# Attention probabilities normalised ahead of their transposition, instead of the attention output behind it

**Profiler page.** The page is one execution under the profiler, slowest core; times in us unless marked ns, Lnnn a source line. Parts: engine busy times, 40 slices in busy tenths (PEclk is TensorE's granted clock), DMA queues, the critical chain, the costliest instruction groups (busy, mean ns, idle before and its releaser), DMA issues. The chain is left out here.

```text
span 1605.9 us, 33926 instructions
## 1 busy us (share of the span) xinstructions
PE 1408.6 (88%) x12036; PEld 1265.0 (79%) x12036; DVE 988.0 (62%) x2337; ACT 902.3 (56%) x2314; POOL 495.3 (31%) x529
## 2 busy tenths in 40 slices
PE   1899999999999999972899999368999999649998
PEld 0678888888888888862799999268888888549997
DVE  5556666666666666663344444347888887566666
ACT  3355555555555555530888888257788888432222
POOL 4112222222222222222656655523333332130000
PEclk9999999999999999985899999679999999769999
DMA  5211111110101011001867663298887876141100
GB/s 164 96 37 37 41 41 42 37 42 30 44 31 44 28 41 42 7 6 31 299 225 245 229 230 123 83 169 151 150 151 150 151 146 113 52 150 42 52 11 21
DMA packets 100331, 151.85 MB, mean 95 GB/s; under 512 B 25942, under 2 KB 86942, under 8 KB 99878
## 3 DMA queue, kind: packets, MB, share of 16 engines
q1 hardware_dynamic: 96070, 143.11, 33.7%
q0 software_dynamic: 4096, 6.57, 1.5%
HBM read 124.24 MB, written 41.91 MB: 103 GB/s over the span
## 5 line engine op out<-in xcount | busy, mean ns | idle before, releaser
L972 ACT ACTIVATE a_probs<-a_ps_scores,a_minus_max 100x361 f32<-100x361 f32 x256 | 143.9, 562 | 186.7 <-DVE a_minus_max L1035 186.7
L1035 DVE TENSOR_REDUCE a_minus_max<-a_ps_scores 100x2 f32<-100x722 f32 x128 | 116.3, 909 | 107.1 <-PE a_ps_scores L850 106.2
L1612 DVE TENSOR_REDUCE a_minus_max<-a_ps_scores 100x1 f32<-100x361 f32 x256 | 133.7, 526 | 52.9 <-PE a_ps_scores L1432 52.3
L1542 ACT ACTIVATE a_probs<-a_ps_scores,a_minus_max 100x361 f32<-100x361 f32 x256 | 147.6, 577 | 31.4 <-DVE a_minus_max L1612 31.0
L1042 DVE COPY a_probsT<-a_ps_probsT 121x600 f32<-121x600 f32 x128 | 100.2, 783 | 94.8 <-PE a_ps_probsT L859 92.7
L859 PE MATMUL a_ps_probsT<-identity,a_probs 100*121 100x100 f32 x768 | 130.9, 280 | 0.9 <-DVE a_probsT L1042 0.8
L103 PE MATMUL a_ps_ring<-a_ctxT_hi,a_wk_hi 128*128 128x362 f32 x320 | 119.7, 374 | 12.1 <-PEq L91 5.4
L859 PEld LDWEIGHTS a_ps_probsT<-identity,a_probs 100*121 100x121 f32 x768 | 106.7, 184 | 25.1 <-issue 17.4
L1441 PE MATMUL a_ps_probsT<-identity,a_probs 100*121 100x100 f32 x768 | 121.2, 266 | 0.8 <-DVE a_probsT L1618 0.5
L1441 PEld LDWEIGHTS a_ps_probsT<-identity,a_probs 100*121 100x121 f32 x768 | 117.5, 187 | 3.8 <-issue 3.3
L103 PE MATMUL a_ps_ring<-a_wv_hi,a_ctxT_hi 128*121 128x512 f32 (+1 forms) x288 | 113.4, 394 | 0.7 <-DVE a_kT_lo L1632 0.3
(11 more groups left out here) (379 smaller groups left out, 4587.3 us busy)
## 6 DMA issues: line engine op xcount, KB each, us to landing
e_w_raw<-in_moe_w_dram SPq DMA_DIRECT2D x80, 512.0 KB, 6.6
a_keys_stacked<-keys_scratch SPq DMA_DIRECT2D x96, 181.0 KB
moe_x_scratch<-in_ctxT_dram SPq DMA_DIRECT2D x16, 1008.0 KB
a_ctx_raw<-in_ctxT_dram SPq DMA_DIRECT2D x33, 361.0 KB, 6.5
e_gate<-gates_scratch SPq DMA_DIRECT2D x4, 1600.0 KB, 6.8
keys_scratch<-a_kT_hi SPq DMA_DIRECT2D x16, 362.0 KB, 8.1
keys_scratch<-a_kT_lo SPq DMA_DIRECT2D x16, 362.0 KB, 9.0
e_x_rows<-moe_x_scratch SPq DMA_DIRECT2D x20, 256.0 KB, 2.8
```

Of the source, the lines that this page charges most:

```text
L972: act.activation(probs[h % 4][:, 0:SC], s_ps[h % 2][0:S, 0:SC], ACT.Exp, bias=minus_max[:, h % 4:h % 4 + 1], accum_out=row_sum[:, local, h ...
L1035: dve.tensor_reduce(minus_max[:, h % 4:h % 4 + 2], s_both[0:S, :, 0:SC], AX.X, ALU.max, negate=True).then_inc(neg_max, 1)
L1542: act.activation(probs[h % 4][:, 0:SC], s_ps[score_bank(local, h)][0:S, 0:SC], ACT.Exp, bias=minus_max[:, h % 4:h % 4 + 1], accum_out=row_ ...
L1612: dve.tensor_reduce(minus_max[:, h % 4:h % 4 + 1], s_ps[score_bank(local, h)][0:S, 0:SC], AX.X, ALU.max, negate=True).then_inc(neg_max, 1)
```

**Timings so far.**

| what | before |
|---|---|
| median of 3 runs | 1608.78 us (1603.83 to 1608.82) |
| the profiled execution: its time / its span | 1607.64 us / 1605.9 us |
| TensorE busy (PE) | 1408.6 us, 88% |
| VectorE busy (DVE) | 988.0 us, 62% |
| ScalarE busy (ACT) | 902.3 us, 56% |
| GpSimd busy (POOL) | 495.3 us, 31% |
| TensorE busy from 240 to 340 us, inside the first attention | 98.77 us of 100 |
| VectorE, ScalarE, GpSimd busy in the same 100 us | 63.60, 52.21, 26.86 us |
| granted TensorE clock in the same 100 us | 1.00 |

**Task.**

```python
q = (query @ Wq + bq).reshape(b, sq, 16, 64)
k = (key @ Wk + bk).reshape(b, key.shape[1], 16, 64)
v = (value @ Wv + bv).reshape(b, value.shape[1], 16, 64)
scores = jnp.einsum('bqhd,bkhd->bhqk', q, k) / 8.0
attn = jax.nn.softmax(scores, axis=-1)
out = jnp.einsum('bhqk,bkhd->bqhd', attn, v).reshape(b, sq, 1024)
out = out @ Wo + bo + residual
```

**Modification.** GpSimd multiplies each head's 100x361 probabilities by their inverse sums, in place, one step behind the exponential; VectorE makes an inverse per head instead of one for eight. The transposition comes three steps behind instead of two, the value products five and seven behind, now in steps 0, 4, 8 and 12 of a batch instead of 2, 6, 10 and 14. There are six buffers of probabilities instead of four. The RB jobs, the spread inverses and the product with the output go away. ScalarE reads the output's high part straight from PSUM, and VectorE instead of GpSimd makes the low part. Two value projections of each batch move by a step (3 to 4 and 11 to 12).

```diff
-LAG_T, LAG_V = 2, 3
+LAG_T, LAG_V = 3, 5
+PROBS = 6
...
-    if h == 2:
-        jobs.append(("RB", prev, (1,)))
-    if h == 10:
-        jobs.append(("RB", batch, (0,)))
     if h >= 2 and h % 2 == 0:
         jobs.append(("K", nxt, (h // 2 - 1,)))
-    if h in (3, 5, 7):
-        jobs.append(("V", batch, (1, (h - 3) // 2)))
-    if h in (11, 13, 15):
-        jobs.append(("V", nxt, (0, (h - 11) // 2)))
+    if h in (4, 5, 7):
+        jobs.append(("V", batch, (1, {4: 0, 5: 1, 7: 2}[h])))
+    if h in (12, 13, 15):
+        jobs.append(("V", nxt, (0, {12: 0, 13: 1, 15: 2}[h])))
...
-    plan = Plan(side_jobs0, prologue, ("K", "Q", "V", "RB", "XT"), ("K", "Q", "OP", "XT", "logits", "ranks"), RING, 2)
+    plan = Plan(side_jobs0, prologue, ("K", "Q", "V", "XT"), ("K", "Q", "OP", "XT", "logits", "ranks"), RING, 2)
...
-        probs = [sb(f"probs{k}", [S, KT * KR]) for k in range(4)]
+        probs = [sb(f"probs{k}", [S, KT * KR]) for k in range(PROBS)]
         pT = [sb(f"probsT{k}", [KR, 2, KT, S]) for k in range(2)]
         minus_max = sb("minus_max", [S, 4])
-        row_inv, inv_wide = sb("row_inv", [S, hpo]), sb("inverse_wide", [S, hpo, dv])
-        o_flat = sb("o_flat", [P, hpo // 2 * S])
+        row_inv = sb("row_inv", [S, 2, H])
...
-        SPLIT_AT, LANG_AT, CHOOSE_AT, RANKS_AT, SCATTER_AT, HIGH_AT = 14, 2, 4, 8, 10, 4
-        n_pads = 4
+        SPLIT_AT, LANG_AT, CHOOSE_AT, RANKS_AT, SCATTER_AT, HIGH_AT = 14, 2, 4, 8, 10, 5
+        n_pads = PROBS
...
-                elif j.kind == "RB":
-                    pe.wait_ge(wide_ready, 2 * b + j.args[0] + 1)
-                    for c in range(hpo // 2):
-                        ins = pe.transpose(bank[:, c * S:(c + 1) * S],
-                                           inv_wide[:, 2 * c:2 * c + 2, :].rearrange("s h v -> s (h v)"),
-                                           t.ident[0:S, 0:S])
...
                             ins.then_inc(scores, 1)
             def turn(name, pair, local, h):
-                pe.wait_ge(exped, G(pair, local, h) + 1)
-                wait(pe, copied, G(pair, local, h) // 2)
+                g = G(pair, local, h)
+                pe.wait_ge(normed, g + 1)
+                wait(pe, copied, g // 2)
                 for k in range(KT):
                     ins = pe.transpose(t_ps[h % 2][0:KR, k * S:(k + 1) * S],
-                                       probs[h % 4][:, k * KR:(k + 1) * KR], t.ident[0:S, 0:S])
+                                       probs[g % PROBS][:, k * KR:(k + 1) * KR], t.ident[0:S, 0:S])
...
             def values(name, pair, local, h):
                 pe.wait_ge(copied, G(pair, local, h) // 2 + 1)
                 if h % hpo == 1:
-                    wait(pe, o_scaled, 2 * (2 * pair + local) + h // hpo)
+                    wait(pe, o_low, 2 * (2 * pair + local) + h // hpo)
...
                         scores_of(name, pair, local, h)
-                    for lag in (LAG_V + 2, LAG_V) if h % 4 == 2 else ():
+                    for lag in (LAG_V + 2, LAG_V) if h % 4 == 0 else ():
...
+            def normalise(pair, local, h):
+                g = G(pair, local, h)
+                pool.wait_ge(inv_ready, g + 1)
+                pool.tensor_scalar(probs[g % PROBS][:, 0:SC], probs[g % PROBS][:, 0:SC],
+                                   row_inv[:, local % 2, h:h + 1], None, ALU.mult).then_inc(normed, 1)
             def inverse_root(k, stats_sem, out_sem, b, links):
...
                     p = back_of(name, pair, local, 1)
+                    if (back := lagged(name, local, h, 1)) is not None:
+                        normalise(pair, *back)
                     if h == 6 and p is not None:
                         pool.wait_ge(base_norm, p + 1)
                         pool.tensor_tensor(xn_bo[:], xn_bo[:], bo_rows[:], ALU.add).then_inc(base_ready, 1)
-                    if h in (0, hpo) and (b := half_of(name, pair, local, h)) is not None:
-                        pool.wait_ge(inv_ready, b + 1)
-                        pool.tensor_copy(inv_wide[:], row_inv[:, :, None].to_broadcast([S, hpo, dv]))\
-                            .then_inc(wide_ready, 1)
-                    if h in (HIGH_AT, HIGH_AT + hpo) and (b := half_of(name, pair, local, h)) is not None:
-                        pool.wait_ge(o_high, b + 1)
-                        pool.tensor_tensor(oT_half(1, b), o_flat[:], oT_half(0, b).bitcast(F32), ALU.subtract)\
-                            .then_inc(o_low, 1)
                     if h == SCATTER_AT and (older := back_of(name, pair, local, 2)) is not None:
...
             def probabilities(name, pair, local, h):
                 g = G(pair, local, h)
                 act.wait_ge(neg_max, g // 2 + 1)
-                wait(act, turned, g - 3)
-                act.activation(probs[h % 4][:, 0:SC], s_ps[h % 2][0:S, 0:SC], ACT.Exp,
+                wait(act, turned, g - PROBS + 1)
+                act.activation(probs[g % PROBS][:, 0:SC], s_ps[h % 2][0:S, 0:SC], ACT.Exp,
                                bias=minus_max[:, h % 4:h % 4 + 1],
                                accum_out=row_sum[:, local, h:h + 1]).then_inc(exped, 1)
...
                                    bank[0:KR, 0:8 * dv].rearrange("k (h v) -> k h v", v=dv))
-                elif j.kind == "RB":
-                    wait(act, o_low, 2 * b + j.args[0])
-                    ins = act.copy(o_flat[:], bank[:, 0:hpo // 2 * S])
...
                     if h in (HIGH_AT, HIGH_AT + hpo) and (b := half_of(name, pair, local, h)) is not None:
-                        act.wait_ge(o_scaled, b + 1)
-                        act.copy(oT_half(0, b), o_flat[:]).then_inc(o_high, 1)
+                        act.wait_ge(av, hpo // 2 * (b + 1))
+                        act.copy(oT_half(0, b), o_ps[:, 0:hpo // 2 * S]).then_inc(o_high, 1)
...
-            def invert_sums(b):
-
-                dve.wait_ge(exped, hpo * (b + 1))
-                dve.reciprocal(row_inv[:], row_sum[:, b // 2 % 2, b % 2 * hpo:(b % 2 + 1) * hpo]).then_inc(inv_ready, 1)
-
-            def scale_o(name, pair, local, h, b):
-
-                dve.wait_ge(av, hpo // 2 * (b + 1))
-                rb = plan.latest(name, pair, (local, h), "RB")
-                dve.wait_ge(job_act, plan.count(rb, "act"))
-                dve.tensor_tensor(o_flat[:], o_ps[:, 0:hpo // 2 * S], o_flat[:], ALU.mult).then_inc(o_scaled, 1)
+            def invert_sum(pair, local, h):
+
+                dve.wait_ge(exped, G(pair, local, h) + 1)
+                dve.reciprocal(row_inv[:, local % 2, h:h + 1], row_sum[:, local % 2, h:h + 1]).then_inc(inv_ready, 1)
+
+            def o_low_part(b):
+
+                dve.wait_ge(o_high, b + 1)
+                dve.tensor_tensor(oT_half(1, b), o_ps[:, 0:hpo // 2 * S], oT_half(0, b).bitcast(F32),
+                                  ALU.subtract).then_inc(o_low, 1)
...
-                    if h in (3, 3 + hpo) and (b := half_of(name, pair, local, h)) is not None:
-                        scale_o(name, pair, local, h, b)
+                    if (back := lagged(name, local, h, 1)) is not None:
+                        invert_sum(pair, *back)
                     if name != "tail" and h % 2 == 0:
                         maximum(pair, local, h)
                     if (back := lagged(name, local, h, LAG_T)) is not None and back[1] % 2:
                         copy_turned(pair, *back)
-                    if h in (0, hpo) and (b := half_of(name, pair, local, h)) is not None:
-                        invert_sums(b)
+                    if h in (HIGH_AT + 1, HIGH_AT + 1 + hpo) and (b := half_of(name, pair, local, h)) is not None:
+                        o_low_part(b)
```

More of the change, by code:

```diff
@@ L702, in attention0 @@
         turned, copied, av = sem("probs_turned"), sem("probsT_copied"), sem("values_done")
-        inv_ready, wide_ready = sem("row_inverse"), sem("inverse_wide")
-        o_scaled, o_high, o_low = sem("o_scaled"), sem("o_high"), sem("o_low")
+        inv_ready, normed = sem("row_inverse"), sem("probs_normalised")
+        o_high, o_low = sem("o_high"), sem("o_low")
         job_done, job_act, job_dve = sem("job_done"), sem("job_act_read"), sem("job_dve_read")
@@ L898, in _ @@
         def _(pool):
-            for k in range(4):
+            for k in range(n_pads):
                 pool.memset(probs[k][:, SC:KT * KR], 0.0).then_inc(pads, 1)
-            pool.wait_ge(pads, 4)
+            pool.wait_ge(pads, n_pads)
             pool.tensor_scalar(gamma[:], gamma[:], t.tanh_g[:, 0:1], None, ALU.mult).then_inc(scaled, 1)
```

**Outcome.** Run time went up by 2.5%.

| what | before | after |
|---|---|---|
| median | 1608.80 us (1603.83 to 1609.24, 4 runs) | 1645.91 us (1645.63 to 1648.30, 4 runs) |
| ratio to before | 1 | 1.0248 (95% interval 1.0222 to 1.0273) |
| the profiled execution: its time / its span | 1607.64 / 1605.9 us | 1646.10 / 1644.4 us |
| first to last scores of the first attention | 637.7 us (72.3 to 710.0) | 676.9 us (69.8 to 746.7) |

The change makes the kernel 2.5% slower, by 37 us. All of it lies in the first attention: from its first scores to its last the trace has 39.2 us more.

What follows compares the result with a forecast made beforehand. TensorE was taken to bound the first attention, its instruction order and few waits setting the time. The terms summed as 1609 - 13 + 44 to 1640 us, put at 1634 us for overlapping stalls, range 1604 to 1656.

Steps and rivals of the forecast that it cites:

- the removed work: First attention, TensorE: four transpositions of inverses per half batch go; 32 halves give back about 9 us.
- the wait of the even head's transposition for VectorE's copy of the head before: First attention, pairs without value products: TensorE stalls 0.4 us for the copy, 64 times, 26 us.
- the light pairs at heads 2 and 10: First attention: scores wait for exponentials, 0.7 us more in even batches, 16 times, 11 us; odd batches 2 us.
- the prediction's floor of 3.5 us: Heads 2 and 10, even batches: exponentials release the next scores no sooner than 3.5 us behind the last.
- a query projection fills the odd batches: Heads 2 and 10, odd batches: a query projection fills most of the exponentials' wait, leaving 2 us more.
- The 4 us for the wait behind the logits: TensorE's 0.54 us wait ahead of the scores should go, eight times, as value products stand there: 4 us.
- GpSimd's product, 5 us for the delayed inverse root: Around heads 10 and 11 the product delays the inverse root VectorE needs, some 0.3 us per batch: 5 us.
- fits ahead of a transposition three steps behind: First attention: GpSimd's product, 1.2 us in every step of 2.6 us, is done before that transposition.
- 6 us were taken off for overlaps: Whole sum: some stalls overlap others, so the forecast was 1634 us instead of 1640.
- The strongest way to the other side: First attention: copy and exponential latencies hide, only removed work counts, 1595 us; faster overall had chance 0.17.

**Why the prediction was right, and which of its sizes were not.**

The prediction was 1634 us, range 1604 to 1656, slower at 0.75; measured were 1645.9 us. The direction and the mechanism hold: TensorE's instruction order in the first attention sets the time, and the new order puts two waits into it that the removed work does not pay for. These two waits, about equal in size, are the main cause: with the first removed 21.6 of the 37 us are gone, and the second, less the removed work, is what is left.

**The first is the wait of the even head's transposition for VectorE's copy of the head before.** The change moves the odd head's transposition into the even step, with only a key projection between it and the next one, while VectorE makes the maximum first and copies then. With the transposition put one step further back (four steps instead of three, nothing else changed) the kernel took 1624.3 us: 21.6 of the 37 us. The prediction had 26 us for it, 0.4 us in each of 64 pairs. The waits listed for it are 17.3 us in 54 (up to 720 us of the trace), each counted from the end of an instruction that overlaps the next.

**The second is the light pairs at heads 2 and 10, where the scores wait for the second exponential of the pair before them.** A pair without value products loses 1.2 us of work, and these also lose the transpositions of inverses and a value projection, 1.56 us, that the change moves one step later, out of the pair. TensorE in such a pair (heads 10) of the kernel before:

```profile
257.32 1.25 PE L874 MATMUL a_ps_o<-a_probsT,a_values 121*64 121x100 f32 x24
258.50 0.56 PE L859 MATMUL a_ps_probsT<-identity,a_probs 100*121 100x100 f32 x3
...
260.51 0.47 PE L103 MATMUL a_ps_ring<-a_wv_hi,a_ctxT_hi 128*121 128x512 f32 x1
...
262.07 0.41 PE L850 MATMUL a_ps_scores<-a_keys_hi,a_queries_hi 64*100 64x362 f32 x2
```

In the kernel with the transposition four steps behind, where the first wait is gone, the waits for exponentials come to 30.9 us against 7.2 before: 24 us more. Less the 9 to 11 us for the removed transpositions that leaves 13 to 15, and that kernel is 15.5 us above the 1608.8 us of before. No run took this wait away, and none kept the value projections in steps 3 and 11 with the new order.

How large both waits are together can be estimated from the distances between scores before and after, with the work that left a pair or came into it taken off:

| heads | pairs | lost, us (estimate) | predicted, us |
|---|---|---|---|
| 6 and 14 | 32 | 17 | 13 (0.4 us each for the copy) |
| 2 and 10 | 32 | 36 | 26 (the same 13, and 11 + 2 for the exponentials) |
| 0, 4, 8, 12 | 64 | -7 (they grew by less than the work that came in) | not told |
| removed transpositions of inverses | | -11 | -9 |

That is 35 us. So the pairs at 2 and 10 were the term that was too small. At heads 2 the prediction's floor of 3.5 us from one pair's scores to the next was too low, as it came from a pair behind the logits: here the router's exponential and what it waits for on VectorE stand ahead of the second exponential, and the floor is 3.8 us (4.0 with the copy's wait). At heads 10 it is 3.55 us. That a query projection fills the odd batches is right: there the kernel after has no listed wait for exponentials at heads 2 and 10.

That TensorE is idle in these pairs was shown by dummy transpositions, about 1.3 us behind the key projection in 15 of the even ones: 2.4 us more at the median instead of some 20. Half of the value products moved out of the full pairs into the others, ahead of the key projection, made the kernel 18 us slower. ScalarE reads that projection between the two exponentials, so it lies on the chain to the next scores, and the light pairs took the 0.65 us in full. The rest of that loss is the splitting of the products and a wait for a bank of the ring.

**The removed work, 9 us, came in.** With the product on GpSimd but the old order, the pairs at heads 2 and 10, which lose nothing but the inverses' transpositions, are 0.33 to 0.35 us shorter than before: 11 us over 32 pairs. With the new order but these transpositions kept, the kernel took 1691.2 us, 45 us more than after: they stand in a light pair and take a bank of the ring that the key projection then waits for. By the distances, 26 of the 45 us are in the pairs with that wait, at heads 2 of even and 10 of odd batches, and 12 in the pair at heads 4 of even batches, where the granted clock was 0.66 to 0.80 in five of the seven even batches from 2 to 14. How much of it is due to the later scaling of the output, which had to move as well, is open.

**The 4 us for the wait behind the logits did not come in.** It is a wait at heads 0 of odd batches. That pair takes 3.54 us before and 4.73 after, which is the 1.2 us of the value products added to it. They stand ahead of the key projection and so did not fill the wait; the scores there now wait 0.36 us for the low part of the keys.

**GpSimd's product, 5 us for the delayed inverse root, was too large, and for the wrong reason.** Left out altogether, it gives back 1.3 us, less than the runs tell apart. VectorE does wait for the inverse root, 9.0 us in all against 1.0 before, but it still waits 8.6 us without the product, and 1.3 us with the product and the transposition four steps behind: the order brings that wait. The duration was estimated rightly, 1.2 us, measured 1.198. That it fits ahead of a transposition three steps behind is right as well, with 1.8 us of waits; the prediction does not say how near the edge that is. With the product in the old order, two steps behind, the kernel took 1656.6 us, 48 us above before: GpSimd's scatters, layer norm and context work delay it, and TensorE stands for it up to 2.0 us at heads 12 and 1.6 at heads 0 in the batches 2 to 14 (47.9 us in the whole stretch). So the longer lag was needed for the product, and its odd number of steps cost 21.6 of the 37 us.

The prediction's own sum was 1640 us, and 6 us were taken off for overlaps. That it came so near is in part luck: the two small terms that were wrong, 4 us saved and 5 us lost, cancel, and half of the 14 us that the two waits were put too low is given back by the full pairs, by the estimate above.

**The strongest way to the other side**, copy and exponentials hiding behind TensorE's queue for 1595 us, did not happen: the trace of after lists 17.3 us of waits for the one and 9.7 for the other.

**What to carry to other kernels.**

When two engines walk the same list of steps, a lag is not only slack: it also decides what stands between two dependent instructions. Count, for each new place, the work between a producer and its next reader; a lag of three steps lost 37 us here, and the same kernel with four lost 15.5. Count too what work leaves a step: here value products and a value projection left the same pairs, and these could not get shorter than the chain to their next scores. Idle time in a step was usable only behind TensorE's last instruction of that chain: about 1.3 us of dummy work behind the key projection was nearly free, and 0.65 us of value products ahead of it was paid in full.

**What the runs showed of the hardware.**

GpSimd's product lengthened some of VectorE's instructions. VectorE's tensor_scalar of the layer norm (100x256, SBUF to SBUF), the kernel before, after, and after without the product:

```profile
L1150 DVE TENSOR_SCALAR a_xn_plus_bo<-a_xn_plus_bo,a_mean_var,a_rstd 100x256 f32<-100x256 f32 x16 | 6.5, 406 | 1.0 <-POOL a_rstd L917 1.0
```

```profile
L1137 DVE TENSOR_SCALAR a_xn_plus_bo<-a_xn_plus_bo,a_mean_var,a_rstd 100x256 f32<-100x256 f32 x16 | 10.5, 653 | 9.0 <-POOL a_rstd L914 9.0
```

```profile
L1135 DVE TENSOR_SCALAR a_xn_plus_bo<-a_xn_plus_bo,a_mean_var,a_rstd 100x256 f32<-100x256 f32 x16 | 6.6, 413 | 8.6 <-POOL a_rstd L914 8.6
```

It goes from 406 to 653 ns and back to 413 ns, while the maximum, which reads PSUM, stays at 909 and 905 ns. The Trainium skill, SBUF — State Buffer, section "Who interferes with whom", says that a tensor_scalar in a two-port mode shares a pair of ports with GpSimd, that whoever comes first keeps the other out, and that a tensor_reduce on this chip never takes part in that. The trace agrees, as the one is longer beside GpSimd's product and the other is not; that this tensor_scalar ran in such a mode no run here shows. Over the 16 times it is 4 us of VectorE's time, and the kernel without the product was only 1.3 us faster.

A wait of TensorE can cost more than its length. With the product in the old order, at heads 12 of an even batch, TensorE stood 2.00 us ahead of 362.26 us. Busy times in the stretches around it (after the stretch's length TensorE, weight loads, VectorE, ScalarE, GpSimd, then the granted clock):

```profile
358.00:361.00 3.00, 2.26 (x16) 1.70 (x15) 2.22 (x5) 2.23 (x6) 2.61 (x4) 1.00 0.00 0
361.00:363.00 2.00, 0.74 (x4) 0.74 (x5) 0.00 (x0) 0.40 (x2) 2.00 (x3) 0.84 0.00 0
363.00:365.00 2.00, 2.00 (x6) 1.54 (x6) 1.82 (x5) 0.00 (x0) 0.37 (x1) 0.50 0.04 8
365.00:367.00 2.00, 2.00 (x22) 1.12 (x22) 0.54 (x2) 0.59 (x1) 1.85 (x3) 0.80 0.00 0
```

The granted clock fell to 0.50, the 1.2 GHz level, and only six matmuls ran from 363 to 365 us. In the even batches 2 to 14 the wait at this place is 1.92 to 2.03 us. In six of the seven the pair's granted clock was 0.77 to 0.83, and it took 7.2 to 7.7 us. In one, with a wait of 2.00 us as well, it was 1.00, and the pair took 6.21 us; there the clock fell two pairs later, behind a wait of 1.62 us, to 0.73, and that pair took 6.37 us instead of 5.2. So each drop cost 1 us or more beyond the wait. The waits of the kernel after, at most 0.9 us in the batches 2 to 14, did not do that: its granted clock is 1.00 over the 100 us from 240 to 340 us.
